# Both batches in each block of the first stage and of the norms, linear-attention scores on row tiles, and GpSimd making the first rotary tables

## The diff under test

The norm takes one or two parts, each with its own buffers and its own half of PSUM, and works through the statistics of all parts, then through the normalised tiles of all. The first stage loses its loop: each of its blocks works on both batches. The norms ahead of the attention stage and behind it become one block each, and the copy ahead of the latter is gone. The first layer's two rotary tables are scaled by GpSimd in two blocks of the first stage, where VectorE scaled them before the attention stage; the scales are loaded at the start. In the third stage the scores read only the 32 rows of a group of heads, each group on its own row tile of TensorE; q is kept in one copy for each of four heads, written by ScalarE alone, and needs no zeros.

```diff
-        def norm(tokens=None, features=None, rms=False, eps=1e-5, dst=None, scale=None, bias=None,
-                 residual=None):
...
+        def norm(*parts, rms=False, eps=1e-5):
...
+                    for k, part in enumerate(parts):
+                        for h in range(NH):
+                            statistics(k, part, range(4 * h, 4 * h + 4))
+                    for k, part in enumerate(parts):
+                        for h in range(NH):
+                            normalise(k, part, range(4 * h, 4 * h + 4))
+                    for k, part in enumerate(parts):
+                        if part.residual is not None:
+                            dve.wait_ge(res_in.sem, res_in.take(NT))
+                            nc.vector.tensor_tensor(part.residual, part.residual, NTOKk[k][:, :, :], ALU.add)
...
+        def first_table(dst, src, k):
+            return nc.gpsimd.tensor_tensor(dst[:, :, :], src[:, :, :],
+                                           QKS[:, k, :].unsqueeze(1).to_broadcast([P, NT, 256]), ALU.mult)
...
-            with nc.Fori(0, B) as b:
-                norm(tokens=x_tiles(b), dst=XS[:, :])
-                norm(features=XS, rms=True, eps=1e-6, dst=XN[:, :], scale=PA[:, 0:1])
...
+            norm(*[Part(tokens=x_tiles(b), dst=XSa[b][:, :]) for b in range(B)])
+            norm(*[Part(features=XSa[b], dst=XNa[b], scale=PA[:, 0:1]) for b in range(B)], rms=True, eps=1e-6)
+
+            with nc.Block() as block:
+                @block.tensor
+                def _(pe):
+                    for i in range(6 * B):
+                        b, h, k = i // 6, i // 3 % 2, i % 3
+                        if i >= 8:
+                            pe.wait_ge(gates_act.sem, i - 7)
+                        nc.tensor.matmul(PS[:, i % 8, :], W3[:, k, :], XNa[b][:, h * HALF:(h + 1) * HALF],
+                                         start=True, stop=True).then_inc(gates_in.sem, 1)
+
+                @block.scalar
+                def _(act):
+                    for i in range(6 * B):
+                        b, h, k = i // 6, i // 3 % 2, i % 3
+                        f, dst = ((ACT.Sigmoid, SIG), (ACT.Tanh, TAN), (ACT.Sigmoid, SCA))[k]
+                        act.wait_ge(gates_in.sem, gates_in.take())
+                        nc.scalar.activation(dst[b][:, h * HALF:(h + 1) * HALF], PS[:, i % 8, :], f,
+                                             bias=PA[:, 2 + k:3 + k]).then_inc(gates_act.sem, 1)
+                    gates_in.settle(act)
+
+                @block.vector
+                def _(dve):
+                    def operands(b, h):
+                        cols = slice(h * HALF, (h + 1) * HALF)
+                        dve.wait_ge(gates_act.sem, gates_act.take(2))
+                        nc.vector.tensor_tensor(SCX[b][:, cols], SIG[b][:, cols], TAN[b][:, cols], ALU.mult)\
+                            .then_inc(scan_in.sem, 1)
+                        dve.wait_ge(gates_act.sem, gates_act.take())
+                        nc.vector.tensor_scalar(SCA[b][:, cols], SCA[b][:, cols], 0.998, 0.001,
+                                                ALU.mult, ALU.add).then_inc(scan_in.sem, 1)
+
+                    def scan(b):
                         dve.wait_ge(scan_in.sem, scan_in.take(4))
-                        nc.vector.tensor_tensor_scan(YT[:, :], SCA, SCX, 0.0, ALU.mult, ALU.add)\
+                        nc.vector.tensor_tensor_scan(YTa[b], SCA[b], SCX[b], 0.0, ALU.mult, ALU.add)\
                             .then_inc(scan_in.sem, 1)
+
+                    def residual(b):
                         dve.wait_ge(scan_in.sem, scan_in.take())
-                        nc.vector.tensor_tensor(X1, YT[:, :], XS[:, :], ALU.add)
...
+                    operands(0, 0)
+                    operands(0, 1)
+                    scan(0)
+                    operands(1, 0)
+                    residual(0)
+                    operands(1, 1)
+                    scan(1)
+                    residual(1)
...
+                @block.gpsimd
+                def _(pool):
+                    pool.wait_ge(tables_loaded, 3 * 16)
+                    first_table(COSL, COS0, 0)
+            norm(*[Part(features=X1[b], dst=XNa[b], scale=PA[:, 1:2]) for b in range(B)], rms=True, eps=1e-6)
+
+            UNITS = 6 * B
...
+                    def output(n):
+                        b, h = n // 2, n % 2
+                        pe.wait_ge(hidden_in.sem, hidden_in.take(3))
+                        for j in range(3):
+                            mm = nc.tensor.matmul(PS[:, 4 + n, :], WOA[:, j, :],
+                                                  HT[b][j][:, h * HALF:(h + 1) * HALF],
+                                                  start=j == 0, stop=j == 2)
+                        mm.then_inc(ffn_in.sem, 1)
+
+                    for i in range(UNITS):
+                        unit(i)
+                        if i % 3 == 1 and i > 3:
+                            output(i // 3 - 1)
+                    output(UNITS // 3 - 1)
...
+                        if i >= 2:
+                            act.wait_ge(silu_in.sem, i - 1)
+                        nc.scalar.activation(SGA[:, i % 2, :], PS[:, 2 * (i % 2), :], ACT.Sigmoid)\
+                            .then_inc(gates_act.sem, 1)
...
+                    pool.wait_ge(tables_loaded, 3 * 16)
+                    first_table(SINL, SIN0, 1)
+            norm(*[Part(features=YTa[b], residual=x_batch(b)) for b in range(B)])
...
-            for b in range(B):
-                norm(tokens=x_tiles(b), dst=XT[:, b, :])
+            norm(*[Part(tokens=x_tiles(b), dst=XT[:, b, :]) for b in range(B)])
...
-                    src = a["qks"][0:1, :, :].partition_broadcast(P)
-                    sp.dma_start(QKS[:, :, :], src.rearrange("p o k n -> p (o k) n")).then_inc(qks_dma.sem, 16)
-                    sp.wait_ge(qks_dma.sem, qks_dma.take(16))
-                    qks_dma.settle(sp)
-                    sp.wait_ge(tables_loaded, 3 * 16)
...
-                    for k in range(2):
-                        make_table(nc.vector, 0, k)
...
+                    sp.wait_ge(wq_loaded, 16)
...
-            with nc.Fori(0, B) as b:
-                with nc.Block() as block:
-                    @block.scalar
-                    def _(act):
-                        nc.scalar.activation(YT[:, :], XT[:, :, :].rearrange("p b s -> p (b s)")
-                                             [:, bass.ds(b * S, S)], ACT.Copy)
-                norm(features=YT, residual=x_batch(b))
+            norm(*[Part(features=XT[:, b, :], residual=x_batch(b)) for b in range(B)])
...
-            QM = BIG[:, 3200:3200 + 4 * S].rearrange("p (t g j s) -> p t g j s", g=4, j=4, s=P)
+            QM = BIG[:, 3200:3200 + S].rearrange("p (t j s) -> p t j s", j=4, s=P)
...
-                    nc.vector.memset(QM, 0.0)
...
-                                pe.wait_ge(qm_act.sem, qm_act.take())
-                                pe.wait_ge(qm_dve.sem, qm_dve.take())
+                                pe.wait_ge(qm_in.sem, qm_in.take())
                             for pair in range(2):
                                 if 0 <= t - 1 < NT:
                                     pe.wait_ge(a_in.sem, a_in.take())
                                 if t < NT:
                                     for g in (2 * pair, 2 * pair + 1):
+                                        rows = slice(32 * g, 32 * g + 32)
                                         mm = nc.tensor.matmul(
                                             PS[:, g, :].rearrange("p (j s) -> p j s", j=4),
-                                            KE[:, t * P:(t + 1) * P], QM[:, t % 2, g, :, :],
-                                            start=True, stop=True)
+                                            KE[rows, t * P:(t + 1) * P], QM[rows, t % 2, :, :],
+                                            start=True, stop=True, tile_position=(32 * g, 0))
                                     mm.then_inc(a_ps.sem, 1)
...
-                            for g in range(3):
-                                rows = slice(32 * g, 32 * g + 32)
-                                for j in range(4):
-                                    q = nc.scalar.activation(QM[rows, t % 2, g, j, :],
-                                                             QP[rows, t * P:(t + 1) * P], ACT.Copy,
-                                                             scale=HM[rows, j:j + 1])
-                            q.then_inc(qm_act.sem, 1)
+                            for j in range(4):
+                                q = nc.scalar.activation(QM[:, t % 2, j, :], QP[:, t * P:(t + 1) * P], ACT.Copy,
+                                                         scale=HM[:, j:j + 1])
```

More of the change, by code:

```diff
@@ L192, in mixed_layers_kernel, with __init__, source @@
         res_in = flow("normalised_tile_for_residual")
-        def norm(tokens=None, features=None, rms=False, eps=1e-5, dst=None, scale=None, bias=None,
-                 residual=None):
```

(151 more changed lines are left out.)

127 lines of the change are left out of this document (19 added, 108 removed).

## The computation

```python
# first stage
xn = rmsnorm(x, w_rms_mix)
g, v, d = xn @ Wg + bg, xn @ Wv + bv, xn @ Wd + bd
a = 0.001 + 0.998 * sigmoid(d)
x = x + linear_scan(sigmoid(g) * tanh(v), a)
yn = rmsnorm(x, w_rms_ffn)
x = x + silu(yn @ W_gate) * (yn @ W_up) @ W_out
# second stage, six layers: local attention (16 heads of 64, rotary tables, window 32), then a gated FFN
q = q * cos * scale + rotate_half(q) * sin * scale      # k likewise, with 1 / scale
# third stage: causal linear attention, 16 heads of 8 features
# fourth stage: eight experts, each takes its top 128 tokens, two matmuls each
```

## The kernel as it stood

| | |
|---|---|
| median of three runs | 2248.99 us (2248.35 to 2253.7) |
| the profiled execution's own time | 2254.9 us |
| its span | 2253.1 us |
| mean granted TensorE clock | 0.93 of full speed |
| busy in the span: TensorE, VectorE, ScalarE, GpSimd | 1972.8, 1755.9, 1446.8, 1241.5 us |
| first stage, first turn of the loop | from 10.8 us to 72.9 us |
| attention's first matmul | at 159.72 us |
| last write of the attention stage | ends at 1818.4 us |
| scores and outputs of linear attention, first batch | from 1879.2 us to about 1929 us |

### One profiled run, no edit

The page is one execution under the profiler, slowest core; times in us unless marked ns, Lnnn a source line. Parts: engine busy times, 40 slices in busy tenths (PEclk is TensorE's granted clock), DMA queues, the critical chain, the costliest instruction groups (busy, mean ns, idle before and its releaser), DMA issues. The chain is left out here.

```text
span 2253.1 us, 80350 instructions
## 1 busy us (share of the span) xinstructions
PE 1972.8 (88%) x33532; PEld 1478.1 (66%) x33532; DVE 1755.9 (78%) x3964; ACT 1446.8 (64%) x5172; POOL 1241.5 (55%) x869
## 2 busy tenths in 40 slices
PE   5549999999999999999999999999999946582577
PEld 2228868688686877868778686886868623241355
DVE  4569969799796987969789697997969657666644
ACT  2219959688695977959689596886959616250122
POOL 1118858578584886848768486784848411120000
PEclk8669999999999999999999999999999967785799
DMA  2001112121120211202122120211101000001000
GB/s 102 0 29 41 42 34 56 30 72 40 36 62 22 75 35 47 56 23 75 28 57 56 32 63 20 63 53 39 55 20 42 25 12 1 0 0 57 0 0 19
DMA packets 88153, 85.54 MB, mean 38 GB/s; under 512 B 15360, under 2 KB 82944, under 8 KB 87168
## 3 DMA queue, kind: packets, MB, share of 16 engines
q1 hardware_dynamic: 87808, 80.62, 12.6%
HBM read 25.51 MB, written 1.05 MB: 12 GB/s over the span
## 5 line engine op out<-in xcount | busy, mean ns | idle before, releaser
L999 POOL TENSOR_TENSOR RN<-N,minus_half 128x8 f32<-128x8 f32 x384 | 632.8, 1648 | 174.0 <-DVE N L927 174.0
L838 ACT ACTIVATE PB<-PS,NMX 128x64 f32<-128x64 f32 x1536 | 469.1, 333 | 30.0 <-DVE NMX L947 29.9
L597 PE MATMUL PS<-WQ,XS 128*128 128x256 f32 x1536 | 435.3, 406 | 14.6 <-SPq L541 12.9
L838 ACT ACTIVATION_READ_ACCUMULATOR PB<-PS,NMX 128x1 f32 x1536 | 343.9, 224 | 0.0
L597 PEld LDWEIGHTS PS<-WQ,XS 128*128 128x128 f32 x1536 | 261.8, 190 | 51.7 <-SPq L541 13.2
L994 POOL TENSOR_TENSOR RR<-R 128x512 f32<-128x512 f32 x192 | 244.8, 1275 | 78.6 <-DVE QK L957 78.6
L821 ACT ACTIVATE QKT<-PS 128x512 f32<-128x512 f32 x384 | 229.0, 596 | 89.0 <-PE PS L683 88.9
L994 POOL TENSOR_TENSOR RR<-R1B,R2B 128x512 f32<-128x512 f32 x192 | 244.6, 1274 | 70.8 <-DVE QK L957 70.8
L267 POOL TENSOR_TENSOR rstd<-ve,minus_half 128x4 f32<-128x4 f32 x40 | 40.5, 1012 | 403.3 <-DVE ve L237 349.4
L957 DVE SCALAR_TENSOR_TENSOR QK<-RN,RR 128x512 f32<-128x512 f32 x384 | 261.7, 682 | 0.6 <-POOL RR L994 0.6
L927 DVE TENSOR_REDUCE N<-SQ 128x8 f32<-128x512 f32 x384 | 259.9, 677 | 0.0
(11 more groups left out here) (212 smaller groups left out, 3665.1 us busy)
## 6 DMA issues: line engine op xcount, KB each, us to landing
VS<-XB SPq DMA_DIRECT2D x384, 96.0 KB, 2.1
VS<-XB SPq DMA_DIRECT2D x288, 32.0 KB, 2.0
WQ<-in_wqkv SPq DMA_DIRECT2D x40, 192.0 KB, 2.7
WO<-in_wo SPq DMA_DIRECT2D x6, 512.0 KB, 4.1
XS<-XT SPq DMA_DIRECT2D x10, 256.0 KB, 3.2
XS<-XT SPq DMA_DIRECT2D x10, 255.8 KB, 3.9
BIG<-in_wgu SPq DMA_DIRECT2D x1, 2048.0 KB, 8.4
W<-in_w SPq DMA_DIRECT2D x6, 341.0 KB, 3.2
```

The source lines that it names most:

```text
L597: mm = nc.tensor.matmul(PQ[:, m % 2, j * 256:(j + 1) * 256], XSb[b][:, t0:t0 + P], WQ[:, pair * 384:pair * 384 + 256], start=True, stop=True)
L838: ex = nc.scalar.activation(PB[:, g % 2, u, :], SC[:, h, DH * t:DH * t + DH], ACT.Exp, bias=NMX[:, u:u + 1], accum_out=PSUMS[:, g % 2, u:u ...
L999: nc.gpsimd.tensor_tensor(RN[:, g % 2, :], N2[:, g % 2, :], minus_half[:, :], ALU.pow)
```

## A guess before measuring

TensorE bounds the untouched long attention block; around it, blocks behind barriers put idle time on the path. Savings of 19 + 1.5 + 7 + 5 + 22 = 54.5 us give 2195 us, range 2180 to 2216 us.

## Timing with the edit

New time over old: 0.9727, so faster.

The changed kernel takes 2189.55 us (median of four runs, 2188.4 to 2190.57) against 2251.05 us before (2248.35 to 2253.7). The ratio is 0.9727, with a 95% interval of 0.971 to 0.9744: 61.5 us or 2.7% less. The profiled spans are 2188.7 and 2253.1 us, 64.4 us apart.

What follows compares the result with a forecast made beforehand.

Steps and rivals of the forecast that it cites:

- First stage: Both batches in each block: norms' heads and tails save about 8 us, gates 7, FFN 3, loop 1; 19 us.
- Ahead of attention: Before attention's first matmul: joint norm saves about 1.5 us, taking the scales' load and rotary tables away saves 7 us.
- Behind attention: After attention's end: the joint second norm saves 4.5 us, dropping the memset 0.5 us.
- Linear attention: Third stage: paired row tiles overlap, scores take about 1.8 us, VectorE's masks bind at about 3.9 us a tile; saves 22 us.
- ScalarE's part: Third stage: ScalarE writes 4 pieces in place of 12, so the first matmul comes earlier; counted within the 22 us.
- The way to a slower kernel: Third stage: row tiles do not overlap and TensorE's clock halves; tile about 10 us, kernel about 2296 us; slower chance 0.02.

## Afterwards

### Why the prediction was right

The forecast was 2195 us, 54.5 us faster than before, and the kernel took 2189.55 us, 61.5 us faster than the 2251.05 us measured beside it. The direction, the places of the gain and most sizes were right; one term was mis-sized, the third stage's linear attention, and it makes up most of the 7 us.

The third stage gave 29.1 us of the gain and the first stage 20.5 us; the stretches ahead of attention and behind it gave 7.9 and 6.0 us. The main cause is that the scores of linear attention run on four row tiles of TensorE at once. Before, they ran over all 128 rows on copies of q padded with zeros. With these matmuls put back on all 128 rows, and all else as changed, the kernel took 2211.95 us, 22.4 us more, and a tile of 128 tokens took the old 5.09 us again. The third stage alone, put into the kernel before, took 2221.60 us in place of 2251.34 us. It is the overlap and not the smaller number of rows: at half the clock, eight score instructions took 7.19 us when all sat on one row tile of 32 rows, and 2.09 us on four. The Trainium skill's page "TensorEngine Tiling (Array Packing)", section "Key Properties", says that different tiles can load weights and multiply in parallel; these two numbers agree.

Step by step:

- **First stage, 19 us forecast.** It gave 20.5 us. By differences of starts, the gates block gave 7.9 us (7 forecast), the FFN block 2.0 us (3 forecast), and the four norms, with the end of the loop, 10.7 us (8 and 1 forecast). With all six joint norms of the kernel split by batch it took 2204.49 us, 14.9 us more, as sums from the traces had it (14 us): what a joint norm saves is one head of transposes and one tail of copies, since VectorE's own work stays (72.60 us in the first stage with split norms, 71.58 us with joint ones). In three more traces with the same first stage it took 1.1 to 2.6 us less, so 20.5 us is one reading of 20 to 23 us.
- **Ahead of attention, 8.5 us forecast** (1.5 us for the joint norm, 7 us for the rotary tables and the load of their scales, which leave this place). It gave 7.9 us, of which the joint norm gave 2.0 us. With the tables given back to VectorE, the stretch from the shifted copies to the first matmul took 8.96 us in place of 5.98 us, but the kernel's time of 2191.99 us is not clearly apart from 2189.55 us. That GpSimd's tables fit under the first stage is shown by their rows: the first takes 4.50 us in a gates block of 18 us.
- **Behind attention, 5 us forecast.** The joint norm and the copy that went gave 6.0 us up to the third stage. The dropped memset gave 0.4 us, since that block waits for its loads anyway: from its start to the first norm behind it 5.31 us pass, against 5.74 us before.
- **Linear attention, 22 us forecast, and the failed size.** The step was: the score matmuls of a pair overlap and take 1.8 us, VectorE's masks then hold a tile of 128 tokens at 3.9 us, and that saves 11 us a batch. The two score blocks gave 13.8 and 15.0 us, 28.8 us in all. The scores took 1.22 us where they waited for no mask, and the tile 3.25 us: two masks of 1.18 us each, and two small instructions of 0.28 and 0.46 to 0.79 us, with hardly a gap between them. The forecast gave no sum for its 3.9 us. The rows of before had the durations: two masks of 1.23 us and two instructions of 0.29 and 0.29 to 0.92 us, which make 3.0 to 3.7 us. VectorE binds by little: in a tile without a wait for a mask TensorE needs 2.99 us itself. The near hit is in part luck, for a second error went the other way. As an estimate from the rows, a tile 1.84 us shorter, eight times, and a first matmul 2.6 us earlier make 17.3 us a batch; the blocks gave less because TensorE ran at half its clock through the first tiles, which cost about 3 us in one tile of the first batch alone. That VectorE's masks bind, as forecast, agrees with the Trainium skill's page "TensorEngine Tiling (Array Packing)", section "PSUM Bottleneck", by which reading PSUM may become the bottleneck once tiles have made TensorE faster.
- **ScalarE's part.** I counted its shorter writing only for the earlier first matmul (1.33 us after the block's start in place of 3.89 us). It does more: with the old writing of q beside the row tiles (12 pieces on ScalarE, one on VectorE), a tile took 4.17 us, and the kernel 2202.32 us. ScalarE was busy in 12.24 of 12.44 us there and VectorE in 12.15, so the run leaves open how the two share the cost. The two halves of the stage's change need each other. The lighter writes alone left the tile at 5.09 us, the row tiles alone stop at 4.17 us.
- **The way to a slower kernel** was that the row tiles do not overlap and TensorE, idle more often, is granted half its clock: 2296 us, or 2210 us without the loss of clock. In the changed kernel they overlap. Without overlap the two cases came out near these prices: 2211.95 us with 128-row scores, and 2283.94 us with all scores on one row tile. But the reason given for the half clock was wrong: TensorE was busy in 81.96 of 82.45 us there. In the changed kernel too the clock stayed at half longer than before, with TensorE busy in 11.15 of 11.83 us: see the last section.

### What to carry to other kernels

When a contraction fills only a quarter of the rows, put its groups on row tiles instead of padding with zeros, and relieve in the same change whoever stands next: here the engines that write q at 4.17 us a tile, then VectorE at 3.25 us. Look at the granted clock with it, for narrow matmuls can keep it at half. To forecast the new rhythm, add up each engine's own durations for one turn and take the longest, before following any chain. Where short blocks follow each other behind barriers, two independent batches in each block save the head and tail of one, some 2 to 3 us a norm here, though the engine that does the work is as busy as ever.

### What the runs showed of the hardware

TensorE can be busy all the time and be granted half its clock. With all score matmuls on one tile of 32 rows, TensorE was busy for 81.96 of 82.45 us of the first batch at a clock of 0.50, that is 1.2 GHz, and the kernel took 2283.94 us. In the second batch the clock rose twice, for one tile's scores each time (0.96 over 1989.32 to 1993.07 us), and fell back though TensorE was never idle between. With the same instructions over 128 rows, the clock averaged 0.56 over the first 5.98 us and was 1.00 from 1850.80 us on. The changed kernel lies between them, as its busy times show:

```profile
core 0: us, PE busy (x) PEld busy (x) DVE busy (x) ACT busy (x) POOL busy (x), PEclk, DMA share, GB/s
1846.07:1857.90 11.83, 11.15 (x62) 4.95 (x62) 6.00 (x8) 3.95 (x13) 2.43 (x2) 0.50 0.00 1
1857.90:1875.00 17.10, 17.10 (x230) 10.06 (x230) 16.63 (x21) 6.51 (x21) 6.34 (x5) 0.99 0.01 2
```

```profile
1851.68 2.39 DVE L1273 TENSOR_TENSOR XT<-PS,BIG 128x1024 f32<-128x1024 f32 x2 [0.60 <-PE PS L1230]
...
1858.05 2.36 DVE L1273 TENSOR_TENSOR COS<-PS,BIG 128x1024 f32<-128x1024 f32 x2 [1.21 <-PE PS L1230]
```

Its clock stayed at 0.50 for 11.83 us with TensorE busy in 11.15 of them. From the second to the third tile of tokens 6.37 us passed there (masks at 1851.68 and 1858.05 us), about 3 us more than at full clock, a cost that the forecast had not seen. What about the narrow matmuls keeps the clock down was not tried further. The Trainium skill's page "TensorE: Matmul & The Clock Gate", section "Part 1: The HAM clock gate", says that the clock is halved by default and that recent activity of TensorE releases it. The 128-row scores agree with this; by it the kernel on one row tile should have run at full clock too, and there the measurement decides.

When the clock rises also differs between programs that have the same code at that place: the first 12 gate instructions took 7.58 us in one (clock 0.70) and 5.39 us in another (clock 1.00). A difference of 2 us between two kernels, as with the tables, is therefore not to be read from one trace.
